# Rows of x for one edge tile in sixteen of layer 0 through TensorE instead of a gather, in a two-layer graph network

**Trace summary.** One profiled execution on the slowest core, in us unless ns is written; L12 is line 12 of the kernel. 1 busy time (PEld: TensorE's weight loads), 2 busy tenths in 40 slices (PEclk: granted clock), 3 DMA queues, 4 the chain that ended last, 5 costly groups with the idle time before them and its releaser, 6 DMA issues.

```text
span 3661.4 us, 52005 instructions
## 1 busy us (share of the span) xinstructions
PE 3400.7 (93%) x19090; PEld 2497.9 (68%) x19090; DVE 1601.2 (44%) x3438; ACT 781.8 (21%) x1959; POOL 2687.0 (73%) x2838
## 2 busy tenths in 40 slices
PE   5888888888888888899999999999999999999998
PEld 3555555555555555566676888887778787778887
DVE  2111111111111111112223777777777777777676
ACT  2222223222222222233332111111111111111111
POOL 6777777777777777777775777777777777777664
PEclk9777777777777777777777999999999999999998
DMA  4222222222222222222221222222222222222211
GB/s 89 36 35 35 35 35 35 37 35 35 35 35 36 36 35 35 35 35 40 43 41 35 46 44 45 46 44 44 44 46 44 45 44 45 46 44 45 46 42 39
DMA packets 353294, 151.19 MB, mean 41 GB/s; under 512 B 278948, under 2 KB 352632, under 8 KB 352888
## 3 DMA queue, kind: packets, MB, share of 16 engines
q0 software_dynamic: 90688, 69.83, 12.9%
q1 hardware_dynamic: 260232, 75.09, 9.4%
q10 hardware_dynamic: 2114, 2.88, 0.5%
HBM read 142.76 MB, written 4.80 MB: 40 GB/s over the span
## 4 chain that ended last, share of the span: by engine, by line
POOL 37%; PE 33%; issue 18%; DMA 9%; DVE 3%; DVEq 0%; POOLq 0%; ACT 0%; SPq 0%
POOL edge L425 37%; PE ps_h L700 9%; DMA edge<-x,resid_sb 6%; PE ps_t L650 4%; PE ps_t L700 4%; PE ps_h L661 4%; PE ps_m L636 4%; PE ps_sums L627 3%; PE ps_nodes L710 2%; DMA edge<-x_dram,resid_sb 2%; PE ps_a L653 1%; DVE picked L881 1%; DVE at_place L873 1%; PE ps_t L692 1%; DMA edge<-e 1%
## 5 line engine op out<-in xcount | busy, mean ns | idle before, releaser
L425 POOL DMA_INDIRECT edge<-x,resid_sb x1564 | 1480.3, 947 | 492.0 <-issue 437.0
L425 POOL DMA_INDIRECT edge<-x_dram,resid_sb x1270 | 1206.4, 950 | 454.6 <-issue 368.1
L700 PE MATMUL ps_h<-x_parts,at_place 125*128 125x480 f32 x3920 | 943.8, 392 | 0.7 <-DVE x_parts L953 0.7
L700 PEld LDWEIGHTS ps_h<-x_parts,at_place 125*128 125x128 f32 x3920 | 731.2, 192 | 106.0 <-DVE x_parts L953 1.0
L838 DVE TENSOR_TENSOR acc<-acc,ps_sums 48x48 f32 x782 | 154.2, 197 | 1396.4 <-PE ps_sums L627 1388.4
L650 PEld LDWEIGHTS ps_t<-ident_sb,edge 128*128 128x128 f32 x1564 | 234.8, 178 | 592.3 <-issue 568.6
L661 PE MATMUL ps_h<-edgeT,w_edge 128*128 128x512 f32 x782 | 587.2, 842 | 0.0
L636 PE MATMUL ps_m<-w_sb,hT 128*128 128x48 f32 x3128 | 540.2, 327 | 0.3 <-ACT hT L533 0.3
L650 PE MATMUL ps_t<-ident_sb,edge 128*128 128x128 f32 x1564 | 321.3, 343 | 222.0 <-DMA edge<-x,resid_sb 198.9
L627 PEld LDWEIGHTS ps_sums<-edge,msg 128*48 128x48 f32 x6256 | 368.1, 133 | 222.0 <-issue 209.7
L636 PEld LDWEIGHTS ps_m<-w_sb,hT 128*128 128x128 f32 x3128 | 486.1, 237 | 25.5 <-ACT hT L533 0.4
(11 more groups left out here) (65 smaller groups left out, 1594.2 us busy)
## 6 DMA issues: line engine op xcount, KB each, us to landing
e_sb<-e SPq DMA_DIRECT2D x196, 192.0 KB
edge<-e SPq DMA_DIRECT2D x196, 128.0 KB
edge<-x,resid_sb POOLq DMA_INDIRECT x1564
edge<-x_dram,resid_sb POOLq DMA_INDIRECT x1270, 2.4
x_win<-xT SPq DMA_DIRECT2D x391, 9.0 KB
acc<-xT ACTq DMA_DIRECT2D x1, 2343.8 KB, 22.3
x_dram<-feats SPq DMA_DIRECT2D x10, 234.4 KB
out<-resid_sb SPq DMA_DIRECT2D x10, 234.4 KB
```

The costliest lines, as they stand in the source:

```text
L425: pool.indirect_dma_start(out=cols, out_offset=None, in_=rows_of, in_offset=bass.IndirectOffsetOnAxis(ap=index, axis=0)).then_inc(done, 16)
L700: last = nc.tensor.matmul(ps_picked[m], lhsT=at_place[:, m, c, :], rhs=x1_parts[:, c, part, :], start=(c == 0 and part == 0), stop=(c == C ...
```

**Starting point.**

- time, median of 3 (lowest, highest): 3664.61 us (3664.36, 3667.89)
- the profiled execution: its time, its span: 3663.32 us, 3661.4 us
- busy share of the span: PE 93%, PEld 68%, DVE 44%, ACT 21%, POOL 73%
- chain that ended last, by engine: POOL 37%, PE 33%, issue 18%, DMA 9%, DVE 3%
- mean granted TensorE clock: 0.866

**Reference program.**

```python
def _L0_gnn_ref(x, edge_index, edge_attr, W1, b1, W2, b2):
    src, dst = (edge_index[0], edge_index[1])
    tmp = jnp.concatenate([x[dst], x[src], edge_attr], axis=1)
    h = jax.nn.relu(tmp @ W1 + b1)
    msg = h @ W2 + b2
    return jax.ops.segment_sum(msg, dst, num_segments=N_NODES)
...
def _L1_gnn_ref(node_feat, edge_feat, src, dst, eps):
    m = jax.nn.relu(node_feat[src] + edge_feat)
    neigh = jax.ops.segment_sum(m, dst, num_segments=N_NODES)
    return (1.0 + eps[0]) * node_feat + neigh
...
x = _layernorm(x + _L0_gnn_ref(x, edge_index, edge_attr_32, W1, b1, W2, b2), axis=-1)
x = _layernorm(x + _L1_gnn_ref(x, edge_attr_48, src, dst, eps), axis=-1)
```

**Change tried.** In layer 0, for iterations 11 to 80, tile 3 of the first group is picked instead of gathered: `x` is loaded row by row in iterations 2 and 3, split into two float32r parts by VectorE in iterations 4 to 8, and each pick is one transpose, one comparison, 20 matmuls and two VectorE operations, spread over three steps. In layer 1 iterations 80 to 97 pick two tiles instead of three and gather the third. The transposed `x`, which starts `acc`, and most of the list of sources are loaded after the first windows; the columns that the picks need are computed in iteration 4 instead of ahead of the loop.

```diff
 NORM_EPS = 1e-5
 UNITS = [(m, c) for m in range(PICKS) for c in range(CHUNKS)]
-SHARES = (UNITS[0:8], UNITS[8:15], UNITS[15:23], UNITS[23:30])
+FEW = 2
+SHARES = {PICKS: (UNITS[0:8], UNITS[8:15], UNITS[15:23], UNITS[23:30]),
+          FEW: (UNITS[0:6], UNITS[6:12], UNITS[12:17], UNITS[17:20]), 0: ((), (), (), ())}
+EARLY_SHARES = (range(4, 7), range(7, 10), (), range(0, 4))
+SPLIT_X = 4
+FIRST_PICK, LAST_PICK = SPLIT_X + PIECES // UNROLL + 2, NORM_ITER + 1
...
+        ps_early_place = ps_sums[0:NP, WIN:WIN + P]
         ps_nodes = pb("ps_nodes", [P, GE])
+        ps_early = ps_nodes[:, 0:CB * D]
...
+        def picks_of(j):
+
+            return 0 if j >= ITERS else PICKS if j <= NORM_ITER else FEW
+
+        def picks_early(j):
+
+            return FIRST_PICK <= j <= LAST_PICK
+
+        def early_to(j):
+
+            return j - FIRST_PICK + 1
...
-        def gathered(S, u):
-
-            return TILES - 1 if S is S1 and u < PICKS else TILES
+        def gathered(S, i, u):
+
+            picked_there = u < picks_of(i) if S is S1 else u == 0 and picks_early(i)
+            return TILES - 1 if picked_there else TILES
...
-            sp.dma_start(src_all[:, first:], src_tiles[:, first:]).then_inc(s_src, 16)
...
+                if i in (2, 3):
+                    for k in range(CHUNKS // 2 * (i - 2), CHUNKS // 2 * (i - 1)):
+                        sp.dma_start(chunks_of(feats)[:, k:k + 1], by_node(x[0:N, :])[:, k:k + 1]).then_inc(s_rows_x, 16)
...
                 loads0(0, None)
+                sp.wait_ge(S0["window"][UNROLL - 1], 16)
+                for c in range(CHUNKS):
+                    sp.dma_start(by_chunk(acc)[:, bass.ds(c, 1), :], by_chunk(xT)[:, bass.ds(c, 1), :]).then_inc(s_xT, 16)
+                first = FIRST * UNROLL * TILES
+                sp.dma_start(src_all[:, first:], src_tiles[:, first:]).then_inc(s_src, 16)
...
-            act.dma_start(acc[0:D, 0:N], xT).then_inc(s_xT, 16)
...
+                if u == 1 and picks_early(i + 2):
+                    if i + 2 == FIRST_PICK:
+                        act.wait_ge(s_listed, 1)
+                    nc.scalar.activation(place_col[:, 0:1], col_place[:, (i + 2) * UNROLL:(i + 2) * UNROLL + 1],
+                                         ACT.Copy).then_inc(S0["column"], 1)
...
+            def early_row(i, u):
+
+
+                wait_group(pe, S0["msg"], i, u, back=3)
+                pe.wait_ge(S0["column"], early_to(i + 2))
+                nc.tensor.transpose(ps_early_place, place_col[:, 0:1].to_broadcast([P, NP]), ident_sb[:, :]).then_inc(S0["row"], 1)
+
+            def pick_early(j, chunks):
+
+                for c in chunks:
+                    if c == 0:
+                        if j == FIRST_PICK:
+                            pe.wait_ge(S0["parts"], PARTS * PIECES)
+                        else:
+                            pe.wait_ge(S0["picked"], 2 * early_to(j - 1) - 1)
+                        pe.wait_ge(S0["places"], early_to(j))
+                    for part in range(PARTS):
+                        last = nc.tensor.matmul(ps_early, lhsT=at_place[:, 0, c, :], rhs=x1_parts[:, c, part, :],
+                                                start=(c == 0 and part == 0), stop=(c == CHUNKS - 1 and part == PARTS - 1))
+                    if c == CHUNKS - 1:
+                        last.then_inc(S0["ten"], 1)
...
+                if u == 2 and picks_early(i + 2):
+                    early_row(i, u)
                 if is_group(i, u - 3):
                     sum_messages(S0, i, u, 3)
...
+                early = i + (2 if u == 3 else 1)
+                if picks_early(early):
+                    pick_early(early, EARLY_SHARES[u])
...
-                    if i + 1 < ITERS:
-                        pick_rows(i + 1, SHARES[u])
+                    pick_rows(i + 1, SHARES[picks_of(i + 1)][u])
...
+            def find_early(j):
+
+                dve.wait_ge(S0["row"], early_to(j))
+                if j > FIRST_PICK:
+                    dve.wait_ge(S0["ten"], early_to(j - 1))
+                nc.vector.tensor_tensor(at_place[:, 0, :, :], ps_early_place.unsqueeze(1).to_broadcast([NP, CHUNKS, P]),
+                                        places_sb[:, :].unsqueeze(2).to_broadcast([NP, CHUNKS, P]), ALU.is_equal).then_inc(S0["places"], 1)
+
+            def select_early(j):
+
+                dve.wait_ge(S0["ten"], early_to(j))
+                if j > FIRST_PICK:
+                    dve.wait_ge(S0["picked"], 2 * early_to(j) - 2)
+                nc.vector.scalar_tensor_tensor(picked[:, :, :].rearrange("p f k -> p k f"),
+                                               iota_sb[:, 0:CB].unsqueeze(2).to_broadcast([P, CB, D]),
+                                               col_rest[:, j * UNROLL:j * UNROLL + 1], ps_early.rearrange("p (k f) -> p k f", f=D),
+                                               ALU.is_equal, ALU.mult).then_inc(S0["picked"], 1)
+                dve.wait_ge(S0["picked"], 2 * early_to(j) - 1)
+                nc.vector.tensor_reduce(edge[:, 0, TILES - 1, D:2 * D], picked[:, :, :], AX.X, ALU.add).then_inc(S0["picked"], 1)
...
+                if (i, u) == (0, 3):
+                    dve.wait_ge(s_xT, 16 * CHUNKS)
...
+                if i == FIRST:
+                    list_places(u)
...
+                if u == 2 and picks_early(i + 2):
+                    find_early(i + 2)
                 if is_group(i, u - 2):
                     offset_messages(i, u, 2)
+                if u == 2 and picks_early(i + 1):
+                    select_early(i + 1)
+                if SPLIT_X <= i < SPLIT_X + PIECES // UNROLL:
+                    dve.wait_ge(s_rows_x, 16 * CHUNKS)
+                    split(divmod((i - SPLIT_X) * UNROLL + u, 2), 0)
...
-
-                dve.wait_ge(s_xT, 16)
                 layer(steps0, 3)
```

More of the change, by code:

```diff
@@ L139, in build @@
         at_place = sb("at_place", [NP, PICKS, CHUNKS, P], F32R)
-        col_place = sb("col_place", [P, SLOTS + UNROLL])
+        col_place = sb("col_place", [P, SLOTS])
         col_rest = sb("col_rest", [P, SLOTS])
@@ L179, in build @@
         ps_m = pb("ps_m", [P, TILES, D])
-        ps_sums = pb("ps_sums", [P, WIN])
-        ps_s = [ps_sums[0:D, :], ps_sums[P // 2:P // 2 + D, :]]
+        ps_sums = pb("ps_sums", [P, WIN + P])
+        ps_s = [ps_sums[0:D, 0:WIN], ps_sums[P // 2:P // 2 + D, 0:WIN]]
+        ps_early_place = ps_sums[0:NP, WIN:WIN + P]
         ps_nodes = pb("ps_nodes", [P, GE])
+        ps_early = ps_nodes[:, 0:CB * D]
         ps_picked = [ps[:, 0:CB * D] for ps in (*ps_h, ps_t[0])]
@@ L208, in build @@
         s_src = sem("s_src")
+        s_listed = sem("s_listed")
+        s_rows_x = sem("s_rows_x")
         N_CONST = 15
@@ L262, in layer @@
                 body(i, u, chunk_of(i), chunk_of(i - 1))
+        def picks_of(j):
[4 more added lines that the diff above has]
+            return j - FIRST_PICK + 1
         def picks_to(j, m):
-            return j * PICKS + m + 1
+            return sum(picks_of(k) for k in range(j)) + m + 1
         def is_group(i, u):
@@ L272, in number, with landed @@
             return piece[0] * 2 + (piece[1] + after)
-        def gathered(S, u):
-            return TILES - 1 if S is S1 and u < PICKS else TILES
+        def gathered(S, i, u):
+            picked_there = u < picks_of(i) if S is S1 else u == 0 and picks_early(i)
+            return TILES - 1 if picked_there else TILES
+        def landed(S, i, u):
+            return 16 * sum(gathered(S, k, u) for k in range(i + 1))
         def groups_of(i):
@@ L435, in gathers @@
                     pool.sem_inc(s_passed, 1)
-                    for t in range(gathered(S, u)):
+                    for t in range(gathered(S, i, u)):
                         gather(edge[:, u, t, D:2 * D], rows_of, src_of(i, u, t), S["rows"][u])
@@ L544, in steps1 @@
                 j, m = (i + 1 + u // 2, (u + 2) % UNROLL)
-                if m < PICKS and j < ITERS:
+                if m < picks_of(j):
                     place_column(j, m)
@@ L645, in steps0 @@
                     wait_group(pe, S0["onehot"], i, u)
-                    pe.wait_ge(S0["rows"][u], i * (16 * TILES) + 16 * TILES)
+                    pe.wait_ge(S0["rows"][u], landed(S0, i, u))
                     for t in range(TILES):
@@ L689, in place_row @@
                 elif j > 0:
-                    pe.wait_ge(S1["places"], picks_to(j - 1, 2 if m == 0 else 1))
+                    pe.wait_ge(S1["places"], picks_to(j - 1, 2 if m == 0 and picks_of(j - 1) > 2 else m))
                 pe.wait_ge(S1["column"], picks_to(j, m))
@@ L696, in pick_rows @@
                 for m, c in units:
-                    if c == 0 and (j == 0 or m == 1 or (m == 2 and j == ITERS - 1)):
+                    if c == 0 and (j == 0 or m == 1 or picks_of(j) < PICKS):
                         pe.wait_ge(S1["places"], picks_to(j, m))
@@ L723, in windowed @@
                     place_row(0, m)
-                pe.wait_ge(S0["parts"], PARTS * PIECES)
```

(39 more changed lines are left out.)

**Effect.** Change in run time: -3.1%.

The changed kernel took 3548.82 us (median of 4 runs, 3546.88 to 3554.33) against 3664.49 us before (3661.44 to 3667.89): a ratio of 0.9687, 95% interval 0.967 to 0.9703, or 115.7 us less. The profiled execution has a span of 3545.0 us, 116.4 us less than before; its mean granted TensorE clock is 0.941 (0.866 before).

A forecast was written before the change was run, and what follows sets the result against it. The prediction took GpSimd's gathers to bound layer 0 and TensorE's pick matmuls the end of layer 1. Its sum was 3665 - 87 (gathers) + 20 (half-clock stretches) - 30 (end of layer 1) - 5 (start) = 3563 us, range 3535 to 3625.

The forecast's parts named there:

- The gathers: Layer 0, GpSimd: one gather fewer in each of 70 iterations, at 1.245 us each, takes 87 us off.
- TensorE keeps up because its clock rises: Layer 0: picks leave TensorE hardly any pauses, so its granted clock is near 1; about 18.8 us an iteration, level with GpSimd.
- The 20 us that half-clock stretches were to give back: Layer 0, TensorE: some stretches at half clock remain despite the picks and add about 20 us.
- The end of layer 1: Last 18 iterations: two picks take 5.1 us off TensorE's 19.4 us; fourteen gathers set 17.5 us; some 30 us go.
- The start: Start of the kernel, 7 gathers in 20 us instead of 16: loading the transposed x later may win about 5 us.
- The rival: Layer 0: clock stays 0.76 under load, 24.7 us an iteration, about 3965 us in all; chance of slower 0.08.

**Why the prediction was right, and where its sum was off.**

The main cause of the 115.7 us is that GpSimd issues fewer gathers where its gathers set the pace. Layer 0 went from 19.98 to 18.84 us an iteration over 70 iterations, 79.4 us. With those gathers put back in place of the picks, and all else as changed, the kernel took 3626.35 us instead of 3548.82 us.

**The gathers (forecast -87 us, measured -79.4 us).** The step was: one gather costs 1.245 us, so 70 of them 87 us. With the tile neither gathered nor picked (its rows left as an earlier iteration wrote them) the kernel took 3544.29 us, 82 us less than with the gather and no pick. The mechanism holds. What is missing of the 87 us is not a wait for TensorE: the idle time between two gathers averages 0.305 us before and after. The gathers themselves got longer. Between the first gathers of iterations 11 and 81 of the changed kernel 45 of 1050 gathers last over 1 us instead of the usual 0.944 us, and the excess over 0.944 us sums to 7.8 us. Before the change 1 of 1120 did, in the same iterations. With neither gather nor pick it is 19 of 1050, with 3.1 us in excess: the 4.7 us between these two excesses are all that the picks cost those iterations (1319.0 us against 1314.3 us). The prediction had no term for this.

**TensorE keeps up because its clock rises (right).** The forecast was that the picks fill TensorE's pauses and that the granted clock goes from about 0.77 to near 1. It went to 0.98, and the pauses for gathers went from 145.0 to 51.5 us in 1200 us. With the picks issued but the tile gathered too, the clock was 0.97 and the time 3630.10 us: the picks raise the clock, and the clock alone is worth nothing. The Trainium skill, "TensorE: Matmul & The Clock Gate", Part 1, says that the throttled clock is the default and that activity releases it; the rows agree (0.76 without the picks, 0.97 with them at the same number of gathers). That TensorE could not have kept up at the old clock is an estimate and not a run: 17.5 us an iteration at the full clock, worked out below, would be some 23 us at 0.76.

**The 20 us that half-clock stretches were to give back (wrong).** The step that failed is the size of TensorE's iteration. It was put at 18.8 us, level with GpSimd, from 13.6 us for the old work, read as busy time of the window from 40 to 60 us, and 0.254 us for a pick matmul, read at the end of layer 1 where the mean clock is 0.94. That window has two pauses for gathers in it, and it begins slow though its clock column reads 1.00 (four transposes took 1.05 us at 40.33 us and 0.60 us at 43.51 us). With every pick matmul issued twice TensorE was never idle, and its iteration of 21.94 us gave the true prices: 3.21 us a group, 12.8 us an iteration, and 0.219 us a matmul. One pick therefore makes 17.5 us, and TensorE has 1.3 us to spare. So nothing was given back that way, and 8 us were lost to the slow gathers instead. The trace of before could have told both prices nearly right, where TensorE runs without a pause at the full clock (start, duration):

```profile
46.73 0.60 PE L650 MATMUL ps_t<-ident_sb,edge 128*128 128x128 f32 x4
...
49.95 0.60 PE L650 MATMUL ps_t<-ident_sb,edge 128*128 128x128 f32 x4
```

```profile
2302.36 3.73 PE L700 MATMUL ps_h<-x_parts,at_place 125*128 125x480 f32 x16
2306.02 0.56 PE L627 MATMUL ps_sums<-edge,msg 128*48 128x48 f32 x8
```

That is 3.22 us a group, and 3.66 us for 16 pick matmuls of layer 1, 0.229 us each; an iteration comes to 17.8 us.

**The end of layer 1 (forecast -30 us, measured -29.1 us).** The step was that TensorE's 60 pick matmuls bound the last 18 iterations and that fourteen gathers, 17.5 us, would take over. They did: 17.57 us per iteration by GpSimd's starts, with VectorE now waiting for gathers. Before, GpSimd's starts were 18.55 us apart, less than TensorE's 19.4 us, so TensorE fell behind; 12.6 of the 29.1 us come off after the last iteration's first gather, where it caught up. With three picks put back there the kernel took 3582.09 us, 33.3 us more.

**The start (forecast -5 us, measured -7.8 us).** With the transposed x loaded at the start again the kernel took 3556.73 us, 7.9 us more. The delayed load did it; the later list of sources alone gained nothing.

**The sum.** -7.8 - 79.4 - 29.1 = -116.3 us of the span's 116.4 us. The forecast of -102 us was 14 us short because of the 20 us set aside for the clock, less the 8 us of slow gathers, plus 3 us at the start. That the first two errors had opposite signs was luck. The rival, a clock that stays at 0.76 under a full load, did not come: with every pick matmul issued twice, which kept TensorE busy to 100%, it was 1.00.

**What to carry to other kernels.**

Where one engine's issue rate sets the pace and another runs at a low granted clock because it pauses, work moved to the second can be nearly free (here 4.5 us for 1400 matmuls): price it at the full clock, but check that the loaded engine ends below the other's period. To read an engine's price of a unit of work, take start-to-start times from a stretch with no pauses; busy time over a window with pauses, or at a mixed clock, is too high, here by 1.3 us in 17.5. The parts of a combined change can be told apart by the start times of the pacing engine, iteration by iteration.

**What had not been expected.**

The slow gathers: 45 of the 1050 in the 70 iterations with a pick took over 1 us instead of 0.944 us. A one-hot comparison of VectorE (L893) is running in the first moments of each of the 45: it started between 132 ns before and 38 ns after the gather. Of the 213 gathers in those iterations that meet one which starts 50 ns or more after theirs, none takes more than 954 ns. In the changed kernel's timeline (start, duration):

```profile
1126.82 1.17 POOL L458 DMA_INDIRECT edge<-x,resid_sb  x1 [0.30 <-issue]
1126.83 0.34 DVE L893 TENSOR_TENSOR edge<-iota_sb,rel 128x192 f32<-128x192 f32 x1
```

The slow gathers all end 0.82 to 0.83 us after the comparison does, as this one (1127.17 and 1127.99 us): it is as if they began their work only then. The comparison reads two operands from SBUF. The Trainium skill, "SBUF — State Buffer", section "Who interferes with whom", says that a VectorE instruction with two SBUF inputs contends with a GpSimd instruction that reads SBUF. These rows agree with it, and show that only the beginning of the gather is touched.

The changed kernel's own trace has the comparison in a second form. In layer 1 it reads one of its two operands, the node numbers, from PSUM (`ps_iota`, shown under the name `ps_a`). There 36 gathers met a comparison that started between 132 ns before and 38 ns after them, and none took more than 947 ns; in the whole of layer 0 it is 55 gathers, and all took over 1 us. Nor does another VectorE instruction slow them: in the 70 iterations 58 gathers met the addition of messages in the same way, as long (0.36 us) but with one operand in PSUM, and none took more than 947 ns. One of the 36:

```profile
3453.22 0.94 POOL L458 DMA_INDIRECT edge<-x_dram,resid_sb  x1 [0.30 <-issue]
3453.23 0.35 DVE L893 TENSOR_TENSOR edge<-ps_a,rel 128x192 f32<-128x192 f32 x1
```

An addition of layer 1 that does read two operands from SBUF (L995) slowed 52 of the 112 gathers that it met in this way; in the other 60 cases it started at most 43 ns before the gather or up to 38 ns after it, the gather was as fast as ever, and the addition was held up where they overlapped (it always ended 0.39 to 0.40 us after the gather's start). So the second operand in SBUF is what slows the gather. What it would bring to move it to PSUM in layer 0 too was not run. Why the changed kernel is hit 45 times and the old one once is open: the picks alone do not do it, for with all sixteen tiles gathered 6 of 1120 gathers are slow in the same iterations, whether the tile is picked as well or not.

The granted clock without gather and pick, 0.83 where 0.75 was expected, was the other. The same matmul work then falls in a period shorter by 1.2 us, but TensorE's pauses for gathers sum to 157.8 us in 1200 us, more than the 145.0 us of before, so the share of pauses does not explain it and the cause stays open.
